# TensorE's list in a fused attention and experts kernel: the output projection stands behind the logits, ahead of the third round of scores

## The chip, the core and the metric

The kernel runs on one NeuronCore of a Trainium2 chip. The core has TensorE (matmuls, with a granted clock of 1.2 or 2.4 GHz), VectorE, ScalarE, GpSimd and SyncE. Each works through its own list in order; semaphores tie the lists together. DMA queues move data between HBM and the on-chip memory. The metric is device time in microseconds (us) of one launch.

## What is computed

Sixteen samples. Each has 36 image patches and a class token (37 rows) and 128 rows of text, so S = 165 rows of D = 256. Attention with 16 heads of 16 is followed by a mixture of 8 experts, of which each row takes 2:

```python
h = tokens(x)                      # patches @ W + b, class token ahead
h = concatenate([h, txt], axis=1)  # (16, 165, 256)
h = h + attention(layernorm(h))    # rotary Q, K; causal softmax; out @ W_o.T
h = h + moe(layernorm(h))          # logits, top 2 of 8, expert MLPs, norm, gates
```

In the experts, `gelu(x @ w1 + b1) @ w2 + b2` is added to x, normed, scaled, and weighted with the softmax of the two chosen logits.

## The kernel before

`stage_attention` does the tokens, the attention and the routing; `stage_experts` then runs the experts on the rows that were scattered into slots. Meanwhile the attention stage also converts the expert weights to pairs of fp16 matrices (`w_high`, `w_low`). Matrix products keep fp32 accuracy through such pairs: the function `three` issues three matmuls for each block (L904 to L906).

The attention stage is a software pipeline with one sample for each stage. All engines run `one(b, par)` for b = 0 to 19 (`rounds`), a round b holding work of up to five samples: b + 1 is normed and turned, b projected to Q and K, b - 1 scored, b - 2 exponentiated and weighted, b - 3 projected out, b - 4 routed. From b = 17 on parts fall away; these last rounds are called the drain here. The order in each engine's list is written out by hand in `one`.

TensorE's list in a round: Q and K (`project_qk`, b), `scores`(b - 1) in four parts 0 to 3, interleaved with four parts of `scores_turned`(b - 2), V, the turn of sample b - 4 (`x2_turn`), its `logits` (L1059), its `ranks` (L1071 to L1076), `project`(b - 3), then `maxima_turn`, `x_turn`, `sums` (ones, L1021 and L1028) and `values`. `scores` writes the two banks AS; each half waits in `wait_bank` until VectorE has reduced what stood there:

```python
def wait_bank(b, u):
    await_(pe, "s_max", 8 * b + (u - 2))
```

`maxima` (L699 for parts 0 and 1, L703 for parts 2 and 3) is this reduction. `project` is 12 matmuls of 256 columns into the bank A7; it waits for `ol_ok` (the low half of the attention output, written by VectorE at the head of the round) and `x2t_ok` (A7 read out by ScalarE, L589). `ranks` waits for `cnt_ok`, which VectorE's `choose` (ending in L767) gives after the logits.

VectorE's list: `o_low`, `rotate` (L691), maxima 0 and 1, `choose`(b - 4), the statistics of the next norm (`norm1_stats`, L671 to L677), maxima 2 and 3, `place`(b - 4), `maxima_turned`, `residual`(b - 3) (L747, reads A7 and the rows in HR) with its statistics, one `w_low`, `o_sums` (the reciprocal, L729), `o_norm`, the other `w_low`.

ScalarE: `x2_apply`, `o_high`, `exps` 0, weight loads, copies, `highs` (L548), `exps` 1 and 2 (L557), `gate_exp` (L599), `x2_copy` (L595, into XR), `xn_apply` (L519), `exps` 3 (L561), `w_high`. GpSimd: the rotation's sums, `select` (L430) and `select_tail` (L436), the reciprocal square roots (L410, L412), `gates`, and `scatter`, indirect DMAs of the rows in XR into slots (L462). SyncE: the spreads of K (after `hi_ok`), the load of HR (L287, L277 to L279), the low parts of K, the spreads of Q (after the last `scores_turned`), the maxima, the store of the residual rows, the load of H.

Of the kernel before, what the change touches and what calls it, by code (L numbers as in the profile page):

```python
# [120 lines left out]
def stage_attention(nc, a, wts):  # L121
# [4 lines left out]
    with ExitStack() as ctx:  # L126
# [116 lines left out]
        def await_(eng, name, value):  # L243

            if isinstance(value, int) and value <= 0:
                return
            eng.wait_ge(s[name], value)

        def there(b):

            return not isinstance(b, int) or 0 <= b < NB
# [634 lines left out]
        def _(pe):  # L886
            mm = nc.tensor.matmul
            def embed(tiles):
                for t in tiles:
                    r0, n = tok_tiles[t]  # L890
                    for k in range(KP):
                        if t == 0:
                            pe.wait_ge(patch_in[k], 16)
                        ins = mm(acc[t][0:n, :], pt[:, k, r0:r0 + n], pw[:, k, :], start=(k == 0), stop=(k == KP - 1))
                    ins.then_inc(s["emb_mm"], 1)
# [6 lines left out]
            def three(out, xh_, xl_, wh_, wl_, start, stop):  # L902

                mm(out, xh_, wh_, start=start, stop=False)  # L904
                mm(out, xh_, wl_, start=False, stop=False)
                return mm(out, xl_, wh_, start=False, stop=stop)  # L906
# [21 lines left out]
            def project_qk(b, par):  # L928
                pe.wait_ge(s["xl_ok"], b + 1)
                await_(pe, "rt_ok", 2 * b)  # L930
                for c in range(4):
                    w = slice(c * P, c * P + P)
                    out = AQ[:, c // 2, (c % 2) * S:(c % 2 + 1) * S]
                    for k in range(KD):
                        mm(out, wq_h[:, k, w], xh[:, par, k, 0:S], start=(k == 0), stop=False)
                        mm(out, wq_h[:, k, w], xl[:, par, k, 0:S], start=False, stop=False)
                        ins = mm(out, wq_l[:, k, w], xh[:, par, k, 0:S], start=False, stop=(k == KD - 1))
                ins.then_inc(s["qk_ps"], 1)

            def project_v(b, par, newer):  # L940
                pe.wait_ge(s["xl_ok"], newer)
                for half in range(2):
                    for k in range(KD):
                        t = slice(half * P, half * P + P)
                        ins = three(A6[:, half * D:(half + 1) * D], xh[:, par, k, t], xl[:, par, k, t],
                                    wq_h[:, k, 2 * D:3 * D], wq_l[:, k, 2 * D:3 * D], k == 0, k == KD - 1)
                ins.then_inc(s["v_ps"], 1)
# [41 lines left out]
            def maxima_turn(b):  # L989
                pe.wait_ge(s["s_max"], 8 * b + 8)  # L990
                nc.tensor.transpose(AS[0][0:2 * PAIRS, 0:P], mx_m[:, :, :].rearrange("p a j -> p (a j)"), ident[:, :])
                nc.tensor.transpose(AS[0][0:8, P:2 * P], mx_t[:, :], ident[:, :]).then_inc(s["mt_ps"], 1)

            def scores_turned(b, par, r):

                if r:
                    wait_apart(pe, s["exp_ok"], 8 * b + 2 * r, s["cleared"])
                else:
                    await_(pe, "on_ok", b)
                    wait_apart(pe, s["mrow"], 48 * b + 48, s["cleared"])  # L1000
                a0, n = ST_UNITS[r] if r < 3 else (0, PAIRS)
                for j in range(n):
                    for odd in range(2):
                        rows = slice(64 * odd, 64 * odd + 64)
                        if r < 3:
                            ins = mm(AT[odd][:, j * S:(j + 1) * S], KA[rows, b % 3, a0 + j, 0:P], QA[rows, par, a0 + j, 0:S],  # L1006
                                     start=True, stop=True, skip_group_check=True)
                        else:
                            ins = mm(AT[odd][0:TAIL, j * TAIL:(j + 1) * TAIL], KA[rows, b % 3, j, P:S], QA[rows, par, j, P:S],
                                     start=True, stop=True, skip_group_check=True)  # L1010
                        if j == n - 1:
                            ins.then_inc(s["st_ps"], 1)
# [27 lines left out]
            def project(b):  # L1040
                pe.wait_ge(s["ol_ok"], b + 1)
                await_(pe, "x2t_ok", b)
                for half in range(2):
                    for k in range(KD):
                        t = slice(half * P, half * P + P)
                        ins = three(A7[:, half * D:(half + 1) * D], oh[:, k, t], ol[:, k, t], wo_h[:, k, :], wo_l[:, k, :],
                                    k == 0, k == KD - 1)
                ins.then_inc(s["pj_ps"], 1)

            def x2_turn(b):  # L1050
                pe.wait_ge(s["x2_ok"], b + 1)
                turn(A7, xn, "x2t_ps")

            def logits(b):
                pe.wait_ge(s["x2t_ok"], b + 1)
                pe.wait_ge(s["v_ok"], 2 * min(b + 4, NB))
                for half in range(2):
                    for k in range(KD):
                        ins = mm(LG[:, half, :], x2T[:, k, half * P:(half + 1) * P], rw[:, k, :],  # L1059
                                 start=(k == 0), stop=(k == KD - 1))  # L1060
                ins.then_inc(s["lg_ps"], 1)

            def ranks(b):
                pe.wait_ge(s["cnt_ok"], b + 1)
                await_(pe, "slot_ok", b)
                if b == NB - 1:
                    for i, part in enumerate((run[:, :], cnt[:, 0, :], cnt[:, 1, :])):
                        mm(AQ[:, 0, 0:E], ones_b[:, 0:1].to_broadcast([P, P]), part, start=(i == 0), stop=(i == 2))
                for half in range(2):
                    out = RK[:, half, :]  # L1070
                    mm(out, upper[:, :], cnt[:, half, :], start=True, stop=False)  # L1071
                    ones = ones_b[:, 0:1].to_broadcast([P, P])
                    mm(out, ones, bases[:, :], start=False, stop=False)
                    if half:
                        mm(out, ones, cnt[:, 0, :], start=False, stop=False)
                    ins = mm(out, ones, run[:, :], start=False, stop=True)  # L1076
                ins.then_inc(s["rk_ps"], 1)
# [5 lines left out]
            def one(b, par):  # L1083
                if there(b):
                    project_qk(b, par)
                if b == 0:
                    embed(range(3, len(tok_tiles)))
                    pe.wait_ge(s["rows_in"], 48)
                if there(b - 1):
                    scores(b - 1, 1 - par, 0)  # L1090
                if there(b - 2):
                    scores_turned(b - 2, par, 0)
                if there(b - 1):
                    project_v(b - 1, 1 - par, b + 1 if there(b) else b)
                if there(b - 4):
                    x2_turn(b - 4)
                if there(b - 1):
                    scores(b - 1, 1 - par, 1)
                if there(b - 2):
                    scores_turned(b - 2, par, 1)  # L1100
                if there(b - 4):
                    logits(b - 4)
                if there(b - 1):
                    scores(b - 1, 1 - par, 2)
                if there(b - 2):
                    scores_turned(b - 2, par, 2)
                if there(b - 4):
                    ranks(b - 4)
                if there(b - 3):
                    project(b - 3)  # L1110
                if there(b - 1):
                    scores(b - 1, 1 - par, 3)
                if there(b - 2):
                    scores_turned(b - 2, par, 3)
                if there(b - 1):
                    maxima_turn(b - 1)
                if there(b + 1) and there(b):
                    x_turn(b + 1)
                if there(b - 2):
                    sums(b - 2)  # L1120
                if there(b + 1) and there(b):
                    x_lessen(b + 1, 1 - par)
                if there(b - 2):
                    values(b - 2, par)

            rounds(pe, one)

# [428 lines left out]
```

## Time and profile before

| | us |
|---|---|
| median of three runs | 716.87 |
| lowest, highest | 716.58, 718.7 |
| the profiled execution | 713.12 |
| its span, first to last instruction | 711.4 |

Busy over the span: TensorE 582.9 us (82%), VectorE 478.8 (67%), POOL (GpSimd) 427.2 (60%), ScalarE 360.1 (51%). The attention stage ends near 396 us, the experts fill the rest, where TensorE works nearly without a pause. A row of the order of time gives the start and the duration of one instruction or of several alike (x4), what it writes and reads, and in brackets for how long its engine had stood before it and what released it. PE is TensorE, DVE VectorE, ACT ScalarE, SPq SyncE's DMA queue. The granted clock (PEclk) is a share of 2.4 GHz, so 0.50 is 1.2 GHz.

### The profile page before, as it was taken

How to read it: one execution, taken by the hardware profiler on the slowest of the kernel's cores; microseconds unless marked ns; L12 is line 12 of the kernel's file. 1: busy time of each engine (PE TensorE's matmuls, PEld its weight loads, DVE VectorE, ACT ScalarE, POOL GpSimd, SP SyncE). 2: the span in 40 equal slices, each digit the busy share in tenths (PEclk: the TensorE clock that was granted, in tenths of full speed). 3: DMA queues.
4: the chain of work that ended last, by engine and by line, in shares of the span. 5: the costliest groups of instructions: out<-in, count | busy, mean ns of one | idle time of the engine just before them, and what ended most of it. 6: DMA issues, size and time to landing. Idle time of an engine off the chain costs nothing. (4 is left out here: it accounts for less than half of the span.)

```text
span 711.4 us, 20894 instructions
## 1 busy us (share of the span) xinstructions
PE 582.9 (82%) x7129; PEld 463.3 (65%) x7130; DVE 478.8 (67%) x1254; ACT 360.1 (51%) x750; POOL 427.2 (60%) x512
## 2 busy tenths in 40 slices
PE   4846878888888888977772099999999999999990
PEld 2624556656566665655551079898898898987770
DVE  0436778888888898897753245777667766866751
ACT  1124566656565566664522074564654645645640
POOL 5313447777877778758755212755756657667643
PEclk9887898879778888797865589999999999999995
DMA  7333444434444444443211650423323233233222
GB/s 241 94 107 103 108 114 128 125 88 137 122 122 127 135 129 130 117 115 93 71 51 49 181 206 16 61 47 45 52 38 59 45 44 47 32 42 51 33 24 22
DMA packets 77133, 63.12 MB, mean 89 GB/s; under 512 B 39084, under 2 KB 72152, under 8 KB 76664
## 3 DMA queue, kind: packets, MB, share of 16 engines
q1 hardware_dynamic: 49512, 30.23, 15.7%
q0 software_dynamic: 14224, 11.95, 11.0%
q10 hardware_dynamic: 13312, 19.80, 8.8%
q8 instruction: 54, 0.88, 0.6%
q14 instruction: 31, 0.25, 0.1%
HBM read 36.04 MB, written 17.54 MB: 75 GB/s over the span
## 5 line engine op out<-in xcount | busy, mean ns | idle before, releaser
L1255 PE MATMUL HP<-xh,W1H 128*128 128x256 f16 (+1 forms) x464 | 119.8, 260 | 0.5 <-issue 0.5
L1256 PE MATMUL HP<-xl,W1H 128*128 128x256 f16 (+1 forms) x464 | 118.8, 258 | 0.0
L1257 PE MATMUL HP<-xh,W1L 128*128 128x256 f16 (+1 forms) x464 | 118.7, 257 | 0.0
L1270 PE MATMUL OP<-W2H,hh 128*128 x392 | 106.8, 273 | 0.0
L1272 PE MATMUL OP<-W2H,hl 128*128 x392 | 106.8, 273 | 0.0
L1271 PE MATMUL OP<-W2L,hh 128*128 x392 | 106.8, 273 | 0.0
L1350 DVE TENSOR_TENSOR hl<-hf,hh 128x512 f16<-128x512 f32 (+1 forms) x116 | 82.0, 713 | 28.9 <-ACT hh L1317 28.5
L462 POOL DMA_INDIRECT slots<-XR,slotu x64 | 87.5, 1368 | 22.6 <-issue 19.9
L1307 ACT ACTIVATE hf<-HP,stage 128x256 f32<-128x256 f32 (+1 forms) x232 | 88.4, 432 | 23.8 <-PE HP L1257 23.2
L1429 POOL TENSOR_TENSOR xb<-X,b2s 128x512 f32<-128x512 f32 (+1 forms) x29 | 30.5, 1054 | 104.4 <-DVE stage L1358 88.6
L1441 POOL DMA_INDIRECT out<-y,du x49 | 81.8, 1669 | 13.3 <-issue 11.5
L1300 ACT ACTIVATE xh<-XT 128x512 f16<-128x512 f32 (+1 forms) x29 | 15.4, 530 | 107.4 <-PE XT L1241 107.4
L1317 ACT ACTIVATE hh<-hf 128x512 f16<-128x512 f32 (+1 forms) x116 | 65.4, 564 | 5.7 <-ACT hf L1307 0.4
L557 ACT ACTIVATE PT<-AT 128x495 f32<-128x495 f32 (+1 forms) x96 | 46.2, 534 | 32.5 <-PE AT L1006 32.2
L1255 PEld LDWEIGHTS HP<-xh,W1H 128*128 x464 | 45.5, 98 | 11.7 <-issue 0.8
L699 DVE TENSOR_REDUCE mx_m<-AS 128x4 f32<-128x512 f32 x64 | 41.1, 684 | 15.4 <-PE AS L973 15.4
L1387 DVE SCALAR_TENSOR_TENSOR y<-bet,gd,nrm 128x256 f32<-128x256 f32 x49 | 21.9, 480 | 43.8 <-POOL nrm L1449 42.5
L1449 POOL TENSOR_TENSOR nrm<-nrm,gam 128x512 f32<-128x512 f32 (+1 forms) x29 | 48.5, 1672 | 2.7 <-DVE nrm L1375 2.7
L410 POOL TENSOR_TENSOR rs<-rs,mhalf 128x2 f32<-128x2 f32 x32 | 27.6, 863 | 36.8 <-DVE rs L677 36.4
L1257 PEld LDWEIGHTS HP<-xh,W1L 128*128 x464 | 45.4, 98 | 4.7
L1256 PEld LDWEIGHTS HP<-xl,W1H 128*128 x464 | 45.8, 99 | 3.9
L430 POOL TENSOR_SCALAR_AFFINE_SELECT PT<-PT 128x384 f32<-128x384 f32 (+1 forms) x96 | 44.1, 483 | 2.7 <-ACT PT L557 2.7
(197 smaller groups left out, 1518.8 us busy)
## 6 DMA issues: line engine op xcount, KB each, us to landing
stage<-in_w ACTq DMA_DIRECT2D x32, 512.0 KB, 5.9
X<-slots SPq DMA_DIRECT2D x20, 258.0 KB, 2.7
KA<-qkhl SPq DMA_DIRECT2D x96, 41.2 KB
QA<-qkhl SPq DMA_DIRECT2D x96, 41.2 KB
out<-HR SPq DMA_DIRECT2D x15, 128.0 KB
W2L<-in_patch_t SPq DMA_DIRECT2D x6, 288.0 KB, 8.5
H<-in_txt SPq DMA_DIRECT2D x16, 91.0 KB
HR<-in_txt SPq DMA_DIRECT2D x15, 91.0 KB
```

Source lines behind the costliest of these rows:

```text
L462: nc.gpsimd.indirect_dma_start(out=a["slots"], out_offset=bass.IndirectOffsetOnAxis(ap=slotu[0:n, half, c:c + 1], axis=0), in_=XR[0:n, hal ...
L1255: mm(out, wh, xh[:, par, k, 0:n], start=(k == 0), stop=False)
L1256: mm(out, wh, xl[:, par, k, 0:n], start=False, stop=False)
L1257: ins = mm(out, wl, xh[:, par, k, 0:n], start=False, stop=(k == KD - 1))
L1270: mm(OP[par][:, half, :], hh[:, par, f, rows], wh, start=(f == 0), stop=False)
L1271: mm(OP[par][:, half, :], hh[:, par, f, rows], wl, start=False, stop=False)
L1272: ins = mm(OP[par][:, half, :], hl[:, par, f, rows], wh, start=False, stop=(f == KF - 1))
L1307: ins = nc.scalar.activation(hf[:, bank * FB + f, 0:w], HP[bank][:, f, 0:w], ACT.Gelu, bias=b1s[:, bass.ds(e * KF + (bank * FB + f), 1)], ...
L1317: nc.scalar.activation(hh[:, c % 2, f, 0:w], hf[:, f, 0:w], ACT.Copy).then_inc(s["hh_ok"], 1)
L1350: nc.vector.tensor_tensor(hl[:, c % 2, f, 0:w], hf[:, f, 0:w], hh[:, c % 2, f, 0:w], ALU.subtract).then_inc(s["hl_ok"], 1)
L1441: nc.gpsimd.indirect_dma_start(out=a["out"], out_offset=bass.IndirectOffsetOnAxis(ap=du[:, c % 2, half, :], axis=0), in_=y[:, c % 2, half, ...
L1449: nc.gpsimd.tensor_tensor(nrm[:, 0:nh, :], nrm[:, 0:nh, :], of_expert(gam, e, nh), ALU.mult).then_inc(s["scaled_ok"], 1)
```

## The change

In the attention loop of TensorE the call of `project` moves up by four calls: it stands right behind `logits`, ahead of `scores` part 2, `scores_turned` part 2 and `ranks`. Nothing else is changed.

```diff
                 if there(b - 4):
                     logits(b - 4)
+                if there(b - 3):
+                    project(b - 3)
                 if there(b - 1):
                     scores(b - 1, 1 - par, 2)
                 if there(b - 2):
                     scores_turned(b - 2, par, 2)
                 if there(b - 4):
                     ranks(b - 4)
-                if there(b - 3):
-                    project(b - 3)
                 if there(b - 1):
                     scores(b - 1, 1 - par, 3)
```

TensorE's list in a full round, before, from the logits on. The names behind the arrow are what is read; A is the bank A6 (logits and ranks) or A7 (projection):

```order
L1059 MATMUL A<-rw,x2T 128x8 [waits v_ok,x2t_ok]
...
L966 MATMUL AS<-mask_t,ident_b 128x3x37 [waits s_max] x2
L984 MATMUL AS<-KA,QA 37x165 x12
L1006 MATMUL AT<-QA,KA 128x165 [waits exp_ok]
...
L1071 MATMUL A<-cnt,upper 128x8 [waits slot_ok,cnt_ok]
...
L904 MATMUL A<-wo_h,ohl 128x256 [waits x2t_ok,ol_ok]
L905 MATMUL A<-wo_l,ohl 128x256
L906 MATMUL A<-wo_h,ohl 128x256
...
L966 MATMUL AS<-mask_t,ident_b 128x37 [waits s_max] x2
```

The same place now:

```order
L1059 MATMUL A<-rw,x2T 128x8 [waits v_ok,x2t_ok]
...
L904 MATMUL A<-wo_h,ohl 128x256 [waits x2t_ok,ol_ok]
L905 MATMUL A<-wo_l,ohl 128x256
L906 MATMUL A<-wo_h,ohl 128x256
...
L966 MATMUL AS<-mask_t,ident_b 128x3x37 [waits s_max] x2
L984 MATMUL AS<-KA,QA 37x165 x12
L1006 MATMUL AT<-QA,KA 128x165 [waits exp_ok]
...
L1071 MATMUL A<-cnt,upper 128x8 [waits slot_ok,cnt_ok]
...
L966 MATMUL AS<-mask_t,ident_b 128x37 [waits s_max] x2
```

The twelve matmuls of the projection (three of them shown) left the place between the ranks and the fourth scores and stand between the logits and the third scores. The other engines' lists are the same.

In round 17, TensorE before, where there are no scores; the projection stands between the ranks and the last turned scores (L1009):

```order
L1006 MATMUL AT<-QA,KA 128x165 [waits exp_ok]
L1006 MATMUL AT<-QA,KA 128x165 x3
L1071 MATMUL A<-cnt,upper 128x8 [waits slot_ok,cnt_ok]
...
L904 MATMUL A<-wo_h,ohl 128x256 [waits x2t_ok,ol_ok]
...
L1009 MATMUL AT<-QA,KA 37x37 [waits exp_ok]
```

And now:

```order
L904 MATMUL A<-wo_h,ohl 128x256 [waits x2t_ok,ol_ok]
...
L1006 MATMUL AT<-QA,KA 128x165 [waits exp_ok]
L1006 MATMUL AT<-QA,KA 128x165 x3
L1071 MATMUL A<-cnt,upper 128x8 [waits slot_ok,cnt_ok]
...
L1009 MATMUL AT<-QA,KA 37x37 [waits exp_ok]
```

The third turned scores and the ranks of the drain have moved behind the projection.

## Rows read from the trace of the kernel before

**Rows 1.** Stretches: length, busy PE PEld DVE ACT POOL, PEclk, DMA share, GB/s.

```profile
105.00:325.00 220.00, 187.82 (x3038) 136.50 (x3037) 188.91 (x504) 133.34 (x253) 169.07 (x243) 0.82 0.44 122
```

**Rows 2.** VectorE's waits, 105 to 325 us: releaser, total us, times, longest.

```profile
DVE mx_t L703 <- PE AS L984: 8.8, 11, 1.0
DVE HR L747 <- DMA HR<-in_txt: 3.2, 6, 0.9
```

**Rows 3.** Order of time, VectorE, round 10: start us, us, what, xcount, [idle before].

```profile
226.81 1.25 DVE L703 TENSOR_REDUCE mx_t<-AS 128x3 f32<-128x495 f32 x2
229.03 0.57 DVE L703 TENSOR_REDUCE mx_t<-AS 128x1 f32<-128x165 f32 x2 [0.97 <-PE AS L984]
...
230.86 0.69 DVE L747 SCALAR_TENSOR_TENSOR HR<-A,HR 128x512 f32<-128x512 f32 x1 [0.22 <-DMA HR<-in_txt]
```

**Rows 4.** Order of time, TensorE, round 10.

```profile
223.57 0.55 PE L966 MATMUL AS<-mask_t,ident_b 128*128 128x111 bf16 x2
...
224.40 0.32 PE L1006 MATMUL AT<-QA,KA 64*128 64x165 f16 x4
225.75 0.18 PE L1071 MATMUL A<-cnt,upper 128*128 128x8 bf16 x1 [1.03 <-DVE cnt L767]
...
225.94 0.37 PE L904 MATMUL A<-wo_h,ohl 128*128 128x256 f16 x1
...
228.46 0.27 PE L966 MATMUL AS<-mask_t,ident_b 128*128 128x37 bf16 x2
```

**Rows 5.** Order of time, VectorE, round 7.

```profile
169.04 0.56 DVE L703 TENSOR_REDUCE mx_t<-AS 128x1 f32<-128x165 f32 x2 [0.48 <-PE AS L984]
...
171.46 0.69 DVE L747 SCALAR_TENSOR_TENSOR HR<-A,HR 128x512 f32<-128x512 f32 x1 [0.79 <-DMA HR<-in_txt]
```

**Rows 6.** Order of time, TensorE, round 16.

```profile
341.76 0.54 PE L966 MATMUL AS<-mask_t,ident_b 128*128 128x111 bf16 x2
...
343.56 0.27 PE L904 MATMUL A<-wo_h,ohl 128*128 128x256 f16 x1
...
344.86 0.21 PE L966 MATMUL AS<-mask_t,ident_b 128*128 128x37 bf16 x2
```

**Rows 7.** Order of time, SyncE's queue, round 10.

```profile
222.99 2.51 SPq L301 DMA_DIRECT2D KA<-qkhl  x4
225.60 0.49 SPq L287 DMA_DIRECT2D HR<-pe_rows  x1
```

**Rows 8.** Order of time, ScalarE, round 10.

```profile
224.75 0.78 ACT L557 ACTIVATE PT<-AT 128x330 f32<-128x330 f32 x2 [0.84 <-PE AT L1006]
...
228.02 1.09 ACT L519 ACTIVATE xn<-H,nb,rs 128x256 f32<-128x256 f32 x2 [1.46 <-POOL nb L412]
```

**Rows 9.** Order of time, VectorE, round 8.

```profile
194.82 2.22 DVE L729 RECIPROCAL oT<-AT 128x330 f32<-128x330 f32 x1 [0.92 <-PE AT L1028]
```

**Rows 10.** Order of time, VectorE, rounds 15 and 16.

```profile
329.08 0.57 DVE L703 TENSOR_REDUCE mx_t<-AS 128x1 f32<-128x165 f32 x2 [2.20 <-PE AS L984]
...
343.23 1.24 DVE L703 TENSOR_REDUCE mx_t<-AS 128x3 f32<-128x495 f32 x2
345.30 0.56 DVE L703 TENSOR_REDUCE mx_t<-AS 128x1 f32<-128x165 f32 x2 [0.83 <-PE AS L984]
```

**Rows 11.** Order of time, all engines, round 17 of the drain.

```profile
354.54 1.88 PE L1059 MATMUL A<-rw,x2T 128*128 128x8 f32 x8
...
358.69 1.06 ACT L595 ACTIVATE XR<-xn 128x1024 f32<-128x1024 f32 x1 [0.97 <-DMA slots<-XR,slotu]
...
361.55 0.71 ACT L561 ACTIVATE PTt<-AT 37x296 f32<-37x296 f32 x2 [1.81 <-PE AT L1009]
...
362.33 0.82 POOL L436 TENSOR_SCALAR_AFFINE_SELECT PTt<-PTt 37x592 f32<-37x592 f32 x1 [2.09 <-ACT PTt L561]
```

**Rows 12.** TensorE's line L904, by matrices: ns min/median/max, first and last start.

```profile
L904 PE MATMUL A<-wo_h,ohl x64: 269/421/421, 87.0 to 373.3; 128*128 128x256 f16 x64
```

**Rows 13.** Short stretches of round 10, TensorE: length, busy, PEclk, DMA share, GB/s.

```profile
223.50:225.50 2.00, 1.10 (x20) 1.00 0.55 170
```

## The prediction

> **What bounds the kernel now.** I read the stretches first. The attention loop from 105 to 325 us, eleven rounds of some 20 us, keeps VectorE busy for 188.91 of 220 us and TensorE for 187.82 at a mean granted clock of 0.82 [rows 1]. Two engines at 85% with in-order lists mean that neither is the bound alone: they hand work to each other, and the waits between them have to be read. So next come VectorE's waits in that stretch [rows 2]: 8.8 us in 11 waits for the fourth round of scores (L703 behind L984), and 3.2 us in 6 waits for the text rows of HR (L747). The third view is the order of time in one such round (round b = 10) [rows 3, 4].
>
> In it TensorE ends the third scores and their turned ones soon after 224.40, stands 1.03 us for `cnt` of VectorE, does the ranks, then the 12 matmuls of `project` from 225.94 to 228.46 (2.52 us, so at 1.2 GHz), and only then scores(3) [rows 4]. VectorE ends maxima(2) at 226.81 + 1.25 = 228.06 and stands 0.97 us until scores(3) arrive, at 229.03 [rows 3]. So the projection is on the path that sets this round's end, and the wait for `cnt` ahead of it as well. That is what the change touches.
>
> Two other rows say how much of it is to be had. Where the projection ran at 2.4 GHz, in round 7, VectorE still stood 0.48 us for scores(3) [rows 5]: scores(3) needs the banks that maxima(2) empties, and this hand-over stays whatever stands ahead of it. The other is the next thing that VectorE needs, `residual`: in round 10 it starts at 230.86, released not by TensorE but by the DMA of HR [rows 3]; in round 7, with maxima(3) sooner, it stood 0.79 us for the same DMA [rows 5].
>
> **The change, part by part.** Nothing is added or removed; 12 matmuls move ahead of scores(2), scores_turned(2) and the ranks. VectorE, ScalarE, GpSimd and SyncE keep their lists. The projection's own inputs are old by then: `ol` is written at the head of VectorE's round, and the logits ahead of it have waited for the copy out of A7 already. No new wait, no DMA is passed on TensorE's own list.
>
> (a) What the projection hides. At 2.4 GHz the 12 matmuls take 344.86 - 343.56 = 1.30 us (round 16) [rows 6]. Put at 223.57, they fill the 1.03 us that TensorE stood. scores(2) starts at 224.87, and with 224.40 - 223.57 = 0.83 us plus some 0.1 of latency is there at 225.8. VectorE comes to maxima(2) at 226.81 because it is held by choose and the statistics of the next norm, not by TensorE [rows 3]: 1.0 us of cover. Then scores(3) follows maxima(2) at the 0.48 us of round 7, and maxima(3) starts at 228.06 + 0.48 = 228.54 in place of 229.03: 0.5 us sooner.
>
 VectorE then stands 0.4 us that it did not stand before, and gains 0.4 to 0.5 behind it: zero.
>
> (c) What takes its place. HR is filled by four loads that SyncE issues from 225.60, behind the key spreads from 222.99, and these hang on this round's rotation, not on the projection [rows 7]. They land 230.86 - 225.60 = 5.26 us after the first issue. VectorE, 0.5 us sooner at maxima(3), comes to `residual` at 230.1 and waits 0.7 us in place of 0.22. The round gains nothing. Of eleven rounds six already show this wait [rows 2]. For the others the slack of HR does not stand in the trace; its bounds are 0 and the 0.5 us of (a). In rounds in which the wait for scores(3) was at its floor or VectorE waited for H, nothing is to be had at all. I take 0.3 us of gain for all rounds together, near the zero end, since that is what the six rounds show. The other end: all of 8.8 us above 11 x 0.48 = 5.3 us, so 3.5 us.
>
> (d) ScalarE and GpSimd. exps(2) starts 1.3 us later (226.05, before 224.75); in slow rounds 2.6. Behind it on ScalarE stand gate_exp, the copy XR and xn_apply, which waited 1.46 us for GpSimd and started at 228.02 [rows 8]. 226.05 + 0.78 + 1.06 (the copy XR, [rows 11]) = 227.9, with the short gate_exp 228.0: nothing is late. At 1.2 GHz it is 1.2 us late, and the transposes of xn behind it on TensorE, which start after `place` near 230.4, are met just in time. 0, with 0.3 us a round as the bad end.
>
> (e) Sums. The projection at 1.2 GHz was dense work between two light pieces. Now the light pieces lie in a row behind it, and the clock may be low for the sums in rounds where it had recovered. What that costs is shown in round 8, where the reciprocal stood 0.92 us for the sums [rows 9]; in most rounds there is no such wait. I take 0.4 us in all; bounds 0 and 0.9 us in each of four rounds, 3.6.
>
> (f) Rounds 15 and 16 have one norm less on VectorE. Round 15: VectorE stood 2.20 us for scores(3) at 329.08 [rows 10]; 1.2 of it goes, and HR (issued late there) takes it back: 0, at best -0.3. Round 16: VectorE is ready for maxima(2) at 343.23; scores(2) started at 341.76 [rows 6], so with 1.30 us ahead of it is ready at 341.76 + 1.30 + 0.9 = 344.0, 0.75 us late. Its wait for scores(3) shrinks from 345.30 - 343.23 - 1.24 = 0.83 to 0.48. Loss 0.4 us, and no wait for HR stands behind to swallow it. At the bad end 1.2 more (1.2 GHz).
>
> (g) The drain. Round 17 has no scores. The logits end at 354.54 + 1.88 = 356.4; the projection at 1.2 GHz then holds scores_turned(2) until 359.0, exps(2) ends near 360.2, and the copy XR (1.06 us) now lands between it and the last exps, which starts at 361.5: before, XR was done at 359.75 and the last exps started at 361.55 [rows 11]. GpSimd's gates, which also follow the late exps, come close to its last select at 362.33; I put that at 0 to 0.5 us later. Cost 0.2 us (estimate between these); at 2.4 GHz up to 1.2 us of the projection's 2.5 is gained. In round 18 the projection comes out from behind the ranks, but what follows there waits for scattered rows: 0.
>
> Sum: -0.3 (c) + 0.4 (e) + 0.4 (f) + 0.2 (g) = +0.7 us. The profiled execution took 713.12 us, below the three timed ones (716.58 to 718.7), so it would become 713.8 and the median 716.87 + 0.7 = 717.6.
>
> **Rivals.** Faster (A): HR isn't the next limit, because a sooner maxima turn and residual also pull the next round's rotation and with it the loads. For it: five of eleven rounds show no wait for HR. Against it: the loads follow the rotation of their own round, and round 7 with its 0.79 us shows the gain being taken back. Price: the 3.5 us of (c), and with them round 15's 1.2 of (f); against these stand the 0.4 of round 16 and 0.2 of the drain, which drop out if the clock stays high: between -4.7 and -3.0, I take -3.8, 713.1.
>
> The rows of (a) bear on the clock too: it stood at 1.00 of full speed up to the wait for `cnt`, and the projection behind the wait took 2.52 us, the pace of 1.2 GHz [rows 4, 13]. The Trainium skill's page TensorE: Matmul & The Clock Gate, Part 1, says that idleness throttles the clock and sustained activity releases it; by this rule the filled wait would keep the projection at 2.4 GHz, which is the case of A; in this trace the rows agree on the fall.
>
> Slower (B): the projection stays at 1.2 GHz in most rounds, now ahead of scores(2). The median of its matmuls is 421 ns, the shortest 269 [rows 12]. It decides from the point at which projection plus scores(2) exceed the 226.81 - 223.57 = 3.24 us that VectorE leaves: 2.52 + 1.1 does, 1.30 + 0.9 does not. Then, beside (b), exps(2) is 2.6 us late, and (d) with 0.3 us and slow sums (e) fall in most of 13 rounds: some 0.35 us each, 4.5 in all, 721.4. Against it: the clock of round 10 stood at 1.00 of full speed from 223.5 to 225.5 and fell after it [rows 13], behind the place where the projection will stand.
>
> **How the numbers follow.** Forecast 0.64, 717.6, own range 715.2 to 719.8. A 0.15. B 0.16. Something else 0.05. The range holding 8 in 10 reaches part of both: 714.6 to 720.6. A measurement of this kernel tells 0.3% or 2.15 us from no change, that is 714.7 to 719.0. Faster: 0.13 of A and 0.01 of the rest, 0.14. Slower: 0.15 of B, 0.04 of the forecast's upper end and 0.01 of the rest, 0.20. Same: 0.66.
>
> **What would show it.** In the changed profile: the wait of TensorE for `cnt` at L1071 gone or near zero; VectorE's wait for scores(3) near 0.48 us in each round, 5.3 to 6 us in eleven; its wait for HR up from 3.2 us by most of the difference; rounds of the same length as before. A is shown if the HR waits do not grow and the rounds are shorter by 0.3; B if a wait for scores(2) appears on L703 and the reciprocal waits for the sums. The prediction falls if ScalarE's late exps delays xn or the last select in ordinary rounds.

## The result, and the profile after

| | before | changed |
|---|---|---|
| median of 18 runs each, us | 715.81 | 711.32 |
| lowest, highest | 711.63, 718.92 | 706.96, 715.75 |
| the profiled execution | 713.12 | 711.29 |
| its span | 711.4 | 709.6 |

The ratio is 0.9939, 95% interval 0.9917 to 0.996: faster by 0.6%, 4.5 us, where the forecast was 0.7 us slower. The time, 711.32, lies below the range of 715.2 to 719.8. A part of the distance is the base: the sum was added to 716.87, the median of three executions, and that of 18 is 715.81, 1.1 us less. Ratios here and below leave out executions more than 1.5% above the fastest of their kernel. The profiled execution of before was one of the fastest of its kernel, so the two profiles differ by less than the medians, and no single pair of them can settle 4 us.

The stretch of [rows 1] in the changed kernel, same columns:

```profile
105.00:325.00 220.00, 185.44 (x3057) 135.49 (x3056) 189.71 (x500) 133.70 (x257) 172.88 (x245) 0.86 0.44 122
```

The granted clock rose from 0.82 to 0.86, TensorE is busy 2.4 us less. The projection, a group of 64 of its 192 matmuls as in [rows 12], in the changed kernel:

```profile
L904 PE MATMUL A<-wo_h,ohl x64: 269/272/421, 83.0 to 371.1; 128*128 128x256 f16 x64
```

Its median fell from 421 to 272 ns, the pace of 2.4 GHz. VectorE's waits in the same 220 us, as [rows 2]:

```profile
DVE mx_m L699 <- PE AS L973: 8.9, 11, 0.8
DVE mx_t L703 <- PE AS L984: 6.8, 12, 1.3
DVE HR L747 <- DMA HR<-in_txt: 6.6, 9, 1.4
DVE oT L729 <- PE AT L1028: 1.4, 2, 0.7
DVE oT L734 <- PE AT L1028: 0.7, 2, 0.5
DVE oT L729 <- issue: 0.3, 1, 0.3
```

And those of before that did not stand ahead of the prediction:

```profile
DVE mx_m L699 <- PE AS L973: 8.9, 11, 0.8
...
DVE st L671 <- DMA H<-in_txt: 2.6, 2, 1.8
DVE oT L729 <- PE AT L1028: 1.1, 2, 0.9
```

The waits for scores(3) fell by 2.0 us (one of the 12 left is a wait of 1.3 us ahead of maxima(2) in round 15; the other eleven make 5.5, so the fall is 3.3), those for HR rose by 3.4. So far this is the forecast. But the 2.6 us for H (L671, the rows of sample b + 2, needed ahead of maxima(2)) are gone altogether. SyncE's waits, of before and then of the changed kernel, for the last turned scores, ahead of the spreads of Q:

```profile
SPq L301 <- PE AT L1009: 11.1, 10, 2.8
```

```profile
SPq L301 <- PE AT L1009: 4.2, 7, 0.9
```

Behind those spreads in SyncE's list stands the load of H. This is the term that my sum did not have.

TensorE's own wait for `cnt`, of before and then of the changed kernel:

```profile
PE A L1071 <- DVE cnt L767: 12.1, 11, 1.2
```

```profile
PE A L1071 <- DVE cnt L767: 1.8, 9, 0.2
```

Round 10 again, VectorE, as [rows 3]:

```profile
225.27 1.25 DVE L703 TENSOR_REDUCE mx_t<-AS 128x3 f32<-128x495 f32 x2
227.00 0.57 DVE L703 TENSOR_REDUCE mx_t<-AS 128x1 f32<-128x165 f32 x2 [0.48 <-PE AS L984]
...
229.18 0.69 DVE L747 SCALAR_TENSOR_TENSOR HR<-A,HR 128x512 f32<-128x512 f32 x1 [0.45 <-DMA HR<-in_txt]
```

And TensorE, as [rows 4]:

```profile
221.83 0.27 PE L904 MATMUL A<-wo_h,ohl 128*128 128x256 f16 x1
...
223.14 0.27 PE L966 MATMUL AS<-mask_t,ident_b 128*128 128x111 bf16 x2
...
224.20 0.18 PE L1071 MATMUL A<-cnt,upper 128*128 128x8 bf16 x1 [0.20 <-DVE cnt L767]
...
226.00 0.19 PE L966 MATMUL AS<-mask_t,ident_b 128*128 128x37 bf16 x1 [1.46 <-DVE mx_t L703]
```

The projection takes 223.14 - 221.83 = 1.31 us, the wait for `cnt` is down from 1.03 to 0.20, and TensorE now stands 1.46 us for VectorE's maxima(2): the wait has moved to where only VectorE can end it. VectorE meets scores(2) without a wait, scores(3) after 0.48 us, and stands 0.45 us for HR where it stood 0.22.

### The profile page after: what moved, and what is told of

Same layout as the page of the kernel before. It is cut to its first block and busy times, and to the rows that moved or that the text cites. A ratio compares the mean times of both kernels' runs of the same rounds, so it can differ in the third digit from the quotient of the medians.

```text
span 709.6 us, 20894 instructions
## 1 busy us (share of the span) xinstructions
PE 582.5 (82%) x7129; PEld 465.2 (66%) x7130; DVE 473.2 (67%) x1254; ACT 358.6 (51%) x750; POOL 431.2 (61%) x512
## 5 line engine op out<-in xcount | busy, mean ns | idle before, releaser
L462 POOL DMA_INDIRECT slots<-XR,slotu x64 | 89.1, 1392 | 21.2 <-issue 20.3
L1350 DVE TENSOR_TENSOR hl<-hf,hh 128x512 f16<-128x512 f32 (+1 forms) x116 | 77.6, 674 | 28.4 <-ACT hh L1317 27.9
L410 POOL TENSOR_TENSOR rs<-rs,mhalf 128x2 f32<-128x2 f32 x32 | 29.4, 918 | 37.6 <-DVE rs L677 37.3
L699 DVE TENSOR_REDUCE mx_m<-AS 128x4 f32<-128x512 f32 x64 | 41.1, 683 | 16.7 <-PE AS L973 16.7
## 6 DMA issues: line engine op xcount, KB each, us to landing
X<-slots SPq DMA_DIRECT2D x20, 258.0 KB, 2.7
```

The costliest lines, as they stand in the source:

```text
L462: nc.gpsimd.indirect_dma_start(out=a["slots"], out_offset=bass.IndirectOffsetOnAxis(ap=slotu[0:n, half, c:c + 1], axis=0), in_=XR[0:n, hal ...
L1350: nc.vector.tensor_tensor(hl[:, c % 2, f, 0:w], hf[:, f, 0:w], hh[:, c % 2, f, 0:w], ALU.subtract).then_inc(s["hl_ok"], 1)
```

## The experiments

One profile of before can't be set against one of after: the 18 executions of before lie up to 1% apart. So besides timing in five rounds beside the kernel before, I read each profile for the same sums of VectorE's waits between 105 and 325 us and for the length of the loop, from the rotation of round 2 to that of round 15. That length is in one grouped row, of before and then of the changed kernel (317.43 - 64.36 = 253.07 and 315.25 - 62.65 = 252.60 by the single rows):

```profile
L691 DVE TENSOR_TENSOR rc<-AQ,cosT x14: 832/840/845, 64.4 to 317.4; 128x660 f32<-128x660 f32 x14
```

```profile
L691 DVE TENSOR_TENSOR rc<-AQ,cosT x14: 832/839/846, 62.7 to 315.3; 128x660 f32<-128x660 f32 x14
```

The theories. Mine, mended: the load of HR is the next limit and takes back what scores(3) give; the rest of the gain comes through SyncE, whose wait for the last turned scores grows short, so that the spreads of Q and the load of H go out sooner. The rivals: the gain comes from the drain; it comes from the higher clock by itself; HR is no limit. In the expectations below, theory Q is the way through SyncE's queue, S that HR swallows what scores(3) give, D the drain, N scatter.

**Is it there, and in which part.** Both kernels again, and the new place only in the loop or only in the drain.

> The changed kernel once more, for a second profile and an interval of its own. Theory Q (SyncE's queue): with the projection gone from ahead of the last turned scores, SyncE's Q spreads and with them the load of H come sooner, so VectorE never stands for H, where it stood 1.84 and 0.75 us before; ratio to the kernel before 0.992 to 0.996, SyncE's wait for the last turned scores (L1009) near 4 us in place of 11.1 in the stretch 105 to 325 us. Theory D (drain and start): the loop's rounds are as long as before and the gain lies outside them. Theory N: the gain of the first comparison was partly scatter, ratio 0.996 to 1.0.

> The kernel before against itself: the scatter of such a comparison, and a second profile of it. Ratio 0.998 to 1.002. Its profile should show what both profiles with the old place showed: 8.8 to 9.7 us of waits for scores(3) in eleven rounds, SyncE standing 10 to 11 us for the last turned scores, a load of H that comes late once or twice (1.8 to 2.6 us).

> The new place in rounds 3 to 15 only; from round 16 on the old one. Theory Q: the whole gain or a little more, since round 16 loses 0.4 us by the move: ratio 0.991 to 0.996. Theory D: 0.999 to 1.001.

```diff
                 if there(b - 4):
                     logits(b - 4)
+                if there(b - 3) and b < NB:
+                    project(b - 3)
...
-                if there(b - 3):
+                if there(b - 3) and b >= NB:
                     project(b - 3)
```

> The new place from round 16 on only; rounds 3 to 15 as before. Theory Q: no gain, ratio 0.999 to 1.001, or 0.4 us slower. Theory D: the whole gain, 0.992 to 0.996.

```diff
+                if there(b - 3) and b >= NB:
+                    project(b - 3)
...
-                if there(b - 3):
+                if there(b - 3) and b < NB:
                     project(b - 3)
```

Measured, as ratios to the kernel before: changed again 0.9951 (0.9925 to 0.9976), before again 0.9997 (0.996 to 1.0034), only the loop 0.9937 (0.991 to 0.9965), only the drain 0.9974 (0.9947 to 1.0001). The place in the loop alone gives a ratio like that of the whole change; the drain's share is between nothing and half a per cent and can't be told from zero. The rival of the drain falls as the main cause.

A third run of the changed kernel stood beside one of the next variant (below): 0.9932 (0.9906 to 0.9958). With these there are four profiles of the kernel with the new place in the loop, and three with the old one. VectorE's waits in us between 105 and 325 us, and SyncE's for L1009 ("sums" are the rows of L729 and L734, with 0.3 us under "issue" in two of the profiles; "clock" is the granted one):

| | scores(3) | HR | H | sums | SyncE | clock | loop, us |
|---|---|---|---|---|---|---|---|
| before | 8.8 | 3.2 | 2.6 | 1.3 | 11.1 | 0.82 | 253.1 |
| before again | 9.2 | 1.9 | 3.4 | 2.7 | 12.9 | 0.82 | 256.5 |
| only the drain | 9.7 | 2.4 | 1.8 | 2.8 | 10.6 | 0.79 | 254.3 |
| changed | 6.8 | 6.6 | 0 | 2.4 | 4.2 | 0.86 | 252.6 |
| changed again | 6.7 | 6.1 | 0 | 2.7 | 5.0 | 0.88 | 252.1 |
| only the loop | 5.5 | 5.5 | 0.6 | 3.4 | 6.0 | 0.88 | 252.7 |
| changed, third | 5.9 | 5.8 | 0 | 2.3 | 5.1 | 0.88 | 251.0 |

The means are 9.2, 2.5 and 2.6 us at the old place and 6.2, 6.0 and 0.15 at the new one: -3.0 for scores(3), +3.5 for HR, -2.4 for H. That is -1.9 in all, with sums about +0.4, and the loop is shorter by 2.5 us (254.6 to 252.1). The first two terms do swallow each other, as forecast; the third is what is left.

A window of 220 us does not hold the same work in both kernels, since the changed one reaches further into round 15. Counted over the loop itself, from the rotation of round 2 to that of round 15, the means are: scores(3) 10.8 to 6.4 us, HR 4.2 to 8.1, H 2.6 to 0.15, the first scores 10.6 to 11.1, the sums 3.3 to 3.4, and all waits of VectorE that the trace lists 33.6 to 31.2. That is 2.4 us less of waiting in a loop that is 2.5 us shorter, and 0.5 of the first two terms together and 2.4 of H are its larger parts.

**Is the load of H served sooner?** I measured how long before VectorE was ready for H its first load was issued: the start of L671 less its wait, less the issue at L287. In the three kernels of the old place this lead is 9.43 us in the mean of eleven rounds in each, in the four of the new place 9.85, 9.76, 9.62 and 9.61, so 0.28 us more. Round 6 of before shows the wait; the load was issued at 136.96:

```profile
136.96 1.40 SPq L287 DMA_DIRECT2D H<-pe_rows  x1
```

```profile
147.16 0.75 DVE L671 BATCH_NORM_STATS2 st<-H 128x6 f32<-128x256 f32 x2 [1.84 <-DMA H<-in_txt]
```

There the lead was 147.16 - 1.84 - 136.96 = 8.36 us; in the changed kernel it was 9.65 (135.26 to 144.91), without a wait. Round 11, the other wait of before, has the same lead in both kernels (9.13 and 9.11), and only before waited, 0.75 us: there the load itself took longer. So the lead is a part of it, and how fast the load lands another.

**HR moved out of the way.** SyncE issues the load of HR ahead of this round's key spreads instead of among them. Its conditions (the row is normed, the old rows are stored) are kept.

> The kernel before with SyncE's load of HR moved ahead of the key spreads of the round, so that it lands some 7 us sooner. Theory S (HR swallows what the loop gains): alone it takes away the 3.2 us of waits for HR, ratio 0.994 to 0.998, the waits of L747 zero. If HR's wait only stands in for something else that is as late, 0.999 to 1.002.

```diff
+                if there(b - 3) and b - 3 < NB - 1:
+                    await_(sp, "x2_ok", b - 3)
+                    await_(sp, "h2_out", 32 * (b - 3))
+                    load_rows(HR, b - 3, s["hr_in"])
                 if there(b):
                     spread_keys(b)
...
-                if there(b - 3) and b - 3 < NB - 1:
-                    await_(sp, "x2_ok", b - 3)
-                    await_(sp, "h2_out", 32 * (b - 3))
-                    load_rows(HR, b - 3, s["hr_in"])
```

> The changed kernel with the same earlier load of HR. Theory S: its HR waits, 6.1 to 6.6 us in the loop's eleven rounds, go, and the whole gain of the move comes out: ratio to the kernel before 0.984 to 0.990, and to the same kernel with the old place 0.989 to 0.993, where the wait for scores(3) fell by 3.3 us and more. If HR isn't the limit, the ratio stays at 0.994 to 0.995.

The same edit on the changed kernel, once more:

> The changed kernel with HR loaded early, once more: 0.976 to 0.983 if its first comparison holds; 0.984 to 0.990 if it was lucky.

Measured: with the projection at its old place 714.97 us, 0.995 (0.9924 to 0.9977). With it at the new place 704.72 us, 0.9793 (0.9759 to 0.9826), and again 706.28 us, 0.9862 (0.9832 to 0.9893). VectorE's waits of the old place with HR early, and then of the new place with it:

```profile
DVE mx_t L703 <- PE AS L984: 9.4, 11, 1.0
DVE st L671 <- DMA H<-in_txt: 5.0, 3, 2.0
DVE oT L729 <- PE AT L1028: 3.7, 5, 0.9
```

```profile
DVE oT L729 <- PE AT L1028: 6.8, 9, 1.2
DVE mx_t L703 <- PE AS L984: 6.2, 12, 0.6
DVE st L671 <- DMA H<-in_txt: 0.8, 1, 0.8
```

No wait for HR is left in either. With the old place the wait turns up at H (5.0 us), the lead of H being 9.20 us; with the new place at the sums. The move is worth 0.5 to 0.7% with HR where it was and 0.9 to 1.6% (0.9862 and 0.9793 to 0.995) with HR early. So HR was what held the gain down, and the rival "HR is no limit" falls. The intervals of the two comparisons do not meet, and only the second ratio lies in the 0.984 to 0.990 expected of the first: the error between comparisons is larger than an interval says. The medians themselves, 704.72 and 706.28 us, agree.

Where the early load pays: with the old place the loop of its profile is 254.9 us, as long as before; with the new place 250.1 and 247.9 against 252.1 without it. Round 15 gives another 3 us, and with both edits only. There the residual starts 13.8 us after the rotation with the old place and HR early, of which 3.31 are a wait for scores(3), and 13.9 to 15.2 with the new place and HR late, of which 2.3 to 3.9 are a wait for HR. With both edits it is 11.0 and 10.9 us. The changed kernel with HR early is the best version of the study, 1.4 to 2.1% faster than before.

**SyncE's chain by itself.** Two kernels serve H sooner without moving the projection's place against the ranks. In the first the last turned scores stand ahead of the projection and of scores(3):

> The kernel before with the last turned scores moved ahead of the projection, which stays ahead of scores(3). SyncE's Q spreads, and behind them the load of H, are free 2 us sooner, while scores(3) stays as late as before or comes 0.3 us later. Theory Q (the gain comes by way of SyncE): ratio 0.994 to 0.997, no waits for H. Theory S (what pays is the shorter wait for scores(3), in part swallowed by HR): 0.999 to 1.003.

```diff
                 if there(b - 4):
                     ranks(b - 4)
+                if there(b - 2):
+                    scores_turned(b - 2, par, 3)
                 if there(b - 3):
                     project(b - 3)
                 if there(b - 1):
                     scores(b - 1, 1 - par, 3)
-                if there(b - 2):
-                    scores_turned(b - 2, par, 3)
```

In the second SyncE loads H ahead of the spreads of Q:

> The kernel before with SyncE's load of H moved ahead of its wait for the last turned scores and the Q spreads, behind xn. Theory Q (the move gains by freeing SyncE, behind whose wait for the turned scores the load of H stood): VectorE's waits for H (1.8 to 2.6 us in the two profiles with the old place) go, ratio 0.995 to 0.998. If the late H isn't part of the gain: 0.999 to 1.001; slower by up to 0.3% if the Q spreads, now 1.2 us later, are missed by the scores.

```diff
                     spread_keys_low(b)
...
+                if there(b + 2) and there(b):
+                    await_(sp, "xn_ok", b + 2)
+                    load_rows(H, b + 2, s["h_in"])
+                if there(b):
                     spread_queries(b, par)
...
-                if there(b + 2) and there(b):
-                    await_(sp, "xn_ok", b + 2)
-                    load_rows(H, b + 2, s["h_in"])
```

Measured: 719.29 us, 1.0021 (0.9989 to 1.0053), and 721.64 us, 0.9994 (0.9955 to 1.0032). The second ratio leaves out five of twelve executions; with all of them the median is 0.35% above the 719.09 of before. Neither is faster, though both did to H what was meant. By what was written down ahead of the runs, both results speak against theory Q. The traces show why neither is a clean trial of it. VectorE, last turned scores ahead:

```profile
DVE mx_t L703 <- PE AS L984: 14.3, 11, 1.5
DVE oT L729 <- PE AT L1028: 1.7, 3, 0.7
DVE oT L734 <- PE AT L1028: 0.4, 1, 0.4
DVE HR L747 <- DMA HR<-in_txt: 0.2, 1, 0.2
```

The lead of H is 11.1 us and no wait for it is left, HR is down to 0.2; but scores(3), which stand behind the turned scores as well, cost 14.3, 5.1 more than the old place's mean of 9.2, and the loop is 259.9 us. The sum, 14.3 + 0.2 = 14.5 us, is that of the old place, 9.2 + 2.5 + 2.6 = 14.3. H loaded early, TensorE's waits (lines one higher):

```profile
PE A L1072 <- DVE cnt L768: 12.7, 11, 1.2
PE AS L962 <- DMA QA<-qkhl: 5.1, 5, 2.0
...
PE AT L1007 <- DMA QA<-mT_t: 3.1, 2, 2.2
```

Here the lead is 16.6 us and H never waited for, but the spreads of Q and the maxima rows behind it come late: TensorE stands 8.2 us for them, and VectorE 14.1 us for the first scores (8.9 before). The loop is 258.0 us. The waits for H go down as the lead goes up: 5.0 us at 9.20 (old place, HR early), 2.6 at 9.43 (old place), 0.15 at 9.71 (new place), none at 11.1 and 16.6. Single profiles scatter about this: of the kernels below, one waited 1.9 us at 9.51 and one 1.4 at 9.60. That a lead longer by tenths of a us takes the wait for H away is so supported, not shown; that these 2.4 us are what is left of the gain rests on the sums of waits above, since neither of the two kernels that bought the lead elsewhere was faster.

**The projection twice.** Here the result of one of the two copies is thrown away by the other; only the last one signals.

> The projection done twice in each round, at the new place and again at the old one (same values). If what pays is that nothing stands ahead of scores(3), this is as slow as the kernel before or slower, 0.998 to 1.004, with a wait for scores(3) of 0.9 us again where the second copy runs at 1.2 GHz; if what pays is the filled wait and the higher clock, the second copy runs at 2.4 GHz and costs 0.8 us a round less: 0.994 to 0.998.

```diff
                     logits(b - 4)
+                if there(b - 3):
+                    project(b - 3, False)
...
                 if there(b - 4):
                     ranks(b - 4)
                 if there(b - 3):
                     project(b - 3)
```

> The projection done twice at the new place (same values), 2.6 us at 2.4 GHz in place of 1.3, so 223.57 + 2.6 + 0.9 = 227.1 for scores(2) in round 10's terms against 226.81 of VectorE. If VectorE's cover of 1.0 us holds, L703 gets a wait ahead of maxima(2) of some 0.3 us a round, and exps(2) is 2.6 us late; HR's wait swallows the first. If late exps(2) costs the changed kernel, this costs more: 1.3 us a round would be 15 us; ratio 0.994 to 0.998 if only the cover counts, 1.0 to 1.02 if exps(2) does.

```diff
                     logits(b - 4)
+                if there(b - 3):
+                    project(b - 3, False)
+                if there(b - 3):
+                    project(b - 3)
...
                 if there(b - 4):
                     ranks(b - 4)
-                if there(b - 3):
-                    project(b - 3)
```

Measured: one copy ahead of scores(2) and one behind the ranks, ahead of scores(3): 717.82 us, 0.9981 (0.9951 to 1.0011), with a granted clock of 0.94 in the loop. The interval reaches into both of the ranges expected. Both at the new place: 723.59 us, 1.0109 (1.0059 to 1.0158). VectorE in round 12 of the latter:

```profile
268.66 1.25 DVE L703 TENSOR_REDUCE mx_t<-AS 128x3 f32<-128x495 f32 x2 [2.94 <-PE AS L984]
270.39 0.56 DVE L703 TENSOR_REDUCE mx_t<-AS 128x1 f32<-128x165 f32 x2 [0.48 <-PE AS L984]
```

With both copies at the new place there are waits ahead of maxima(2) of up to 2.94 us in six rounds of the loop, 8.3 us in all, and the loop is 260.1 us, 8.0 longer than the changed kernel's. Five of the six stand where the 24 matmuls took 4.2 to 5.3 us, so in part at 1.2 GHz. In the rounds where they took 2.8 us there was none, but for 0.50 us in round 3. So (a)'s cover of 1.0 us was on the small side: two copies at 2.4 GHz, which were expected to pass it by 0.3 us, mostly stayed under it, and it is at the low clock that it is passed. The kernel with two places says more on the clock. Its loop took 250.9 us in its one profile, 1.2 less than the mean of the changed kernel and 3.7 less than the old place's, with 12 matmuls more in each round and a copy still ahead of scores(3). In round 10 that copy took 1.3 us, at 2.4 GHz. Waits of 6.4 us for scores(3), 5.0 for HR and 1.4 for H stayed. What it loses it loses behind the loop: the residual of round 15 starts 16.25 us after the rotation (13.8 and 14.5 in the two profiles of before), behind this wait with the second copy at 1.2 GHz:

```profile
327.74 0.56 DVE L703 TENSOR_REDUCE mx_t<-AS 128x1 f32<-128x165 f32 x2 [3.25 <-PE AS L984]
```

So a filled wait and the high clock do shorten the loop, even with a copy ahead of scores(3). What the clock has in this is seen in the next kernel.

**Only past the ranks.** The smallest move: behind the turned scores, ahead of the ranks, so that the projection fills the same wait for `cnt` but scores(2) and exps(2) keep their time.

> The projection moved only past the ranks: behind the third scores and their turned ones, so that it fills TensorE's wait for cnt, and scores(2) and exps(2) are not delayed. If filling that wait is what pays, whatever is done with scores(2), the ratio is that of the changed kernel, 0.992 to 0.996 (theory Q: the last turned scores come 1 us sooner here too). If the clock is what pays (the projection ran at 2.4 GHz in every round of the changed kernel), then here it runs at 2.4 GHz as well, and its L904 shows 269 to 280 ns. If the gain hangs on the place ahead of scores(2), 0.998 to 1.0.

```diff
+                if there(b - 3):
+                    project(b - 3)
                 if there(b - 4):
                     ranks(b - 4)
-                if there(b - 3):
-                    project(b - 3)
```

> The projection ahead of the ranks once more, since its first comparison rests on few runs (0.9868). If that place is better than the changed kernel's, 0.985 to 0.991; if it was scatter, 0.992 to 0.996.

> The projection ahead of the ranks, beside e15: 0.985 to 0.990 if this place is better by 0.6%, as the first comparisons say; within 0.2% of e15 if not.

The changed kernel beside the last of these: 

> The changed kernel, beside e16 on the same chip: 0.992 to 0.997.

And with the load of HR early: 

> Both that were best: the projection ahead of the ranks (behind the third scores) and the earlier load of HR. If the late exps(2) of the changed kernel cost it anything, this is faster than the changed kernel with early HR (0.9793): 0.972 to 0.979; if the two places are alike, 0.977 to 0.982.

Measured: 0.9868 (0.9846 to 0.9891), 0.9883 (0.9845 to 0.9921) and 0.9924 (0.9894 to 0.9955), the last beside the changed kernel's 0.9932: 710.98 and 712.94 us. The first two looked better than the change by half a per cent, the comparison side by side shows 0.1 to 0.3%, within its error. The loops are alike, 251.6, 252.7 and 251.3 us against the changed kernel's 252.1. In the second of these profiles H was waited for once more, 1.9 us, and its loop is the longest of the three. With HR early the ratio is 0.9851 (0.9813 to 0.9889), between the changed kernel's two with it. So the gain does not come from standing ahead of scores(2). Nor does it need the higher clock of the whole loop: in the first of these profiles the granted clock between 105 and 325 us was 0.83 (0.79 to 0.82 at the old place) and TensorE was busy for 189.4 us, more than before, and its loop is one of the shortest. Its projection took 2.6 to 2.7 us in rounds 3, 9, 13 and 14, at 1.2 GHz, and in the last three of them scores(3) still came after 0.48 to 0.58 us; in round 3 it took 1.29. This move still does two things at once: it fills the wait for `cnt` and it clears the place ahead of scores(3), and it does not tell the two apart. Whether it is better by a tenth or two of a per cent stays open.

## Why the prediction was wrong, step by step

- **What bounds the kernel**: held. The wait for `cnt` is nearly gone (12.1 us to 1.8 in the stretch), the wait for scores(3) stands at 0.48 to 0.58 us in each round, as round 7 had shown.
- **(a), the projection at 2.4 GHz under the cover of maxima(2)**: held, with no wait ahead of maxima(2) in rounds 3 to 14, even in round 7, where most of the twelve matmuls ran at 1.2 GHz. The cover was larger than the 1.0 us worked out for round 10, as the two copies show.
- **(b), at 1.2 GHz**: in the changed profile the projection ran low in rounds 7 and 15 of the loop's rounds. In round 7 it cost no wait; in round 15, with one norm less on VectorE, the wait was 1.29 us, three times the 0.4 I took.
- **(c), HR takes the place**: the mechanism held and was shown twice, by its growth (2.5 to 6.0 us) and by taking the load away. The step that failed is in this part and in the paragraph ahead of (a): "No new wait, no DMA is passed on TensorE's own list", and "in rounds in which ... VectorE waited for H nothing is to be had at all". I followed the projection only past what stands on TensorE's list. By leaving its place ahead of scores(3) it also brought the last turned scores forward, for which SyncE waits with the spreads of Q and the load of H in its queue. SyncE's wait fell from 11 to 13 us to 4 to 6, and VectorE's for H from 2.6 to 0.15. The waits for H, which I had put at nothing, come to 2.4 us in a loop that is 2.5 us shorter; with the net of scores(3), HR and H over the loop, -0.3 should have been -3.0, and the first scores and the sums took 0.6 of it back. That the waits went is measured; that SyncE's earlier issue took them away is argued from the lead, and the two kernels made to try it alone did not bear it out.
- **(d), exps(2) late**: harmless, as forecast. VectorE shows no new wait behind it, and the place ahead of the ranks, which leaves exps(2) its time, gives the same loop.
- **(e), the sums at the low clock**: +0.4 forecast; 2.3 us in the mean at the old place, 2.7 at the new one. Over the whole loop it is 3.3 and 3.4. So the size is neither borne out nor refuted: it lies within the scatter of single profiles, 1.3 to 3.4.
- **(f), rounds 15 and 16**: the rows of VectorE in them:

```profile
323.46 1.25 DVE L703 TENSOR_REDUCE mx_t<-AS 128x3 f32<-128x495 f32 x2 [1.29 <-PE AS L984]
325.19 0.56 DVE L703 TENSOR_REDUCE mx_t<-AS 128x1 f32<-128x165 f32 x2 [0.48 <-PE AS L984]
329.70 0.69 DVE L747 SCALAR_TENSOR_TENSOR HR<-A,HR 128x512 f32<-128x512 f32 x1 [2.91 <-DMA HR<-in_txt]
343.89 1.25 DVE L703 TENSOR_REDUCE mx_t<-AS 128x3 f32<-128x495 f32 x2 [0.43 <-PE AS L984]
345.62 0.57 DVE L703 TENSOR_REDUCE mx_t<-AS 128x1 f32<-128x165 f32 x2 [0.48 <-PE AS L984]
```

  Round 15 gave what scores(3) had cost to HR, as forecast, and in this profile a little more: the residual starts 14.45 us after the rotation, before 13.83; the other profiles of either place in the table have 13.9 to 15.2. In round 16 the new wait is 0.43 us, where I had 0.75, against 0.35 saved: near zero, not +0.4. But the round is 1.3 us longer in the changed profile, with a wait of 2.54 us for the first scores (L699) that this profile of before does not have. Before again has one of 1.97 us, so it is scatter, and the term can't be checked by one pair.
- **(g), the drain**: forecast +0.2. The rows of ScalarE in round 17, as [rows 11]:

```profile
357.80 0.78 ACT L557 ACTIVATE PT<-AT 128x330 f32<-128x330 f32 x2 [1.67 <-PE AT L1006]
...
358.57 1.06 ACT L595 ACTIVATE XR<-xn 128x1024 f32<-128x1024 f32 x1
359.53 0.70 ACT L561 ACTIVATE PTt<-AT 37x296 f32<-37x296 f32 x2
```

  The copy XR does land between exps(2) and the last exps, as forecast. From the rotation of round 15 to that last exps it is 359.53 - 315.25 = 44.28 us, before 361.55 - 317.43 = 44.12 [rows 11]. That looks like the 0.2 of the forecast and is chance: rounds 15 and 16 are 1.9 us longer in it, and round 17, from the residual of round 16 to the last exps, is 12.38 us, before 14.13. Here the projection ran at 2.4 GHz in round 17 (0.27 us each), which (g) had given up to 1.2 us; it gave 1.75. In the other three profiles with the new place it ran at 1.2 GHz, and the same stretch is 13.81, 14.51 and 14.53 us, against 13.96 before again: a cost of some 0.2 us in the mean, as forecast for that clock. Timed alone, the new place in the drain gave 0.9974 (0.9947 to 1.0001), so no cost shows in the time.
- **The rivals.** A, faster at 713.1 by 3.8 us, has the sign and nearly the size, but by luck: its reason, "HR isn't the next limit", is wrong, for the waits for HR grew, and the rounds are shorter by 0.2 us, not 0.3. With the terms that it names its sum runs from -4.7 to -4.1; its other bound, -3.0, follows from none of them. B, slower, did not come: the projection ran at 2.4 GHz in nearly all rounds.

The clock went as (a) assumed: the projection now runs where TensorE stood, it took 1.5 us from its first start to its last end in 12 of the 14 rounds from 3 to 16 where before it was 3, the granted clock of the whole core is 0.876 to 0.894 in the 18 runs (0.867 in the profile of before), and a median matmul of the projection is shorter by a third. The Trainium skill's page TensorE: Matmul & The Clock Gate, Part 1, says that idleness throttles the clock and sustained activity releases it; this case's traces agree in the direction: a median of 421 ns with pauses of some 1.0 us ahead of the projection, 272 with the pauses filled.

What stays open: the medians differ by 4.5 us, the loops of the profiles by 2.5. From the end of the loop to the residual of sample 15 the seven profiles of the table scatter between 56.7 and 61.2 us at either place, so the other 2 us can't be assigned. Nor does the loop of one profile foretell the time: with the last turned scores ahead it was 259.9 us, 5 longer than at the old place, and the kernel was slower by 0.2% only.

## What to carry to other kernels

When work is moved on one engine's list, list also what it no longer stands ahead of, and follow each of those results to the queue that waits for it: here the two terms on the edited list and the one it feeds nearly cancelled, and most of what was left stood behind SyncE's list, where one wait holds a row of spreads and the next load. Count waits of every cause on the bounding engine before and after; a term that "takes the gain back" is then also the next edit: moving that load together with the projection gave 1.4 to 2.1%, the projection alone 0.5 to 0.7%.

## What was not expected of the hardware

GpSimd stands for some 5 us before one of its indirect DMAs, near the last samples, and the trace shows nothing that it waits for. Before, and then the changed kernel:

```profile
320.44 1.35 POOL L462 DMA_INDIRECT slots<-XR,slotu  x1 [4.75 <-issue]
```

```profile
318.27 1.35 POOL L462 DMA_INDIRECT slots<-XR,slotu  x1 [4.76 <-issue]
```

With HR early it is 5.06 us, with the projection at both places 5.58; the scatters around it have 0.2 to 0.3. The rotation sums of round 15 stand behind it on GpSimd, and ScalarE waits for them longest there, 3.43 us before and 3.21 changed; behind ScalarE come round 15's key spreads and the late load of HR. The cause of this stand was not tried. The other surprise is the scatter: the 18 executions of before spread over 1% (711.63 to 718.92 us), so a sum worked out against a single profile carries some 3 us of error that has nothing to do with its terms.
